# A two-layer network on one core: expert weights as the moving operand, a fill of the expert regions by the queue of SyncE, and first loads issued during the norms

## The diff under test

Every phase that follows a norm now takes that norm as a function, allocates the tensors of its first loads ahead of it, and the norm's SyncE program issues those loads behind its own. For the experts these are the router's weights, six of the 27 weight parts and the tables.

In the expert phase the weights are packed anew: a block's up and gate products have the token tile as the stationary operand and 341 hidden columns as the moving one (12 matmuls, where 36 of 128 columns stood). The hidden values then lie with tokens on the partitions, so three float32 transposes (`flip`) turn them in front of the down product. The pipeline runs one block further ahead. All 16 shared blocks come before the experts. The regions of the experts are filled with blank rows by nine transfers from DRAM to DRAM, issued by SyncE between the weight loads of the attention of layer 0; the nine blank writes of GpSimd are gone. The marks of the second choice are written by GpSimd in two halves, each behind the landing of its half of the first scatter. The rows that are read back at the end go to eight buffers (in the space of `xrow` and `wst`) without waiting for one another.

```diff
+                if early is not None:
+                    early(sp)
...
-FIRST = 12
+FIRST = TILES
+PIECES = ((0, 2 * HID0), (2 * HID0, 2 * HID0), (4 * HID0, HT * D))
+FAR = 1 << 20
+FILLS = [(r * REGION, REGION) for r in range(E0)] + [(E0 * REGION, P)]
...
-    POOL_TILES = (2, 5, 8, 11, 14)
+    POOL_TILES = (2, 3, 4, 6)
...
+        def piece(sp, q):
+            at0, n = PIECES[q % HT]
+            sp.dma_start(wst[:, q % NW, 0:n], w_dram[EXPERT[q // HT], :, at0:at0 + n]).then_inc(w_in[q % NW], 16)
+
+        def loads(sp):
+            with nc.allow_non_contiguous_dma(reason="a small table"):
+                sp.dma_start(wr32[:], wr_dram).then_inc(const_in, 16)
+            for q in range(NW):
+                piece(sp, q)
+            sp.dma_start(tab[:], tab_dram).then_inc(const_in, 16)
+            sp.dma_start(ztab[:].rearrange("p r t -> p (r t)"), ztab_dram).then_inc(const_in, 16)
+            sp.dma_start(ident32[:], eye_dram).then_inc(const_in, 16)
+            sp.dma_start(upper[:], upper_dram).then_inc(const_in, 16)
+
+        norm(loads)
...
+        def chosen(r, b):
+            if r:
+                return wst[:].rearrange("p q c -> p (q c)")[:, b * TPB * D:(b + 1) * TPB * D].rearrange(
+                    "p (t d) -> p t d", d=D)
+            return xrow[:, b * TPB:(b + 1) * TPB, 0:D].bitcast(F32)
...
-                sp.wait_ge(m["scat0"], 16 * TILES)
-                sp.wait_ge(m["scatz"], 16 * (E0 + 1))
-                sp.wait_ge(m["scat1"], 16 * TILES)
+                for i in range(4):
+                    sp.wait_ge(m[f"scat{i}"], 8 * TILES)
...
+                sp.wait_ge(m["w_lov"], NQ - len(POOL_TILES))
+                sp.wait_ge(m["w_lop"], len(POOL_TILES))
                 for b in range(B):
                     for r in range(2):
-                        if b:
-                            sp.wait_ge(m[f"z_add{r}"], b)
-                        sp.dma_start(zb[:, r], src[:, r, b]).then_inc(m[f"z_in{r}"], 16)
+                        sp.dma_start(chosen(r, b), src[:, r, b]).then_inc(z_in[r][b], 16)
...
-                pool.wait_ge(m["c_set"], 4)
+                pool.wait_ge(blank_in, 16 * len(FILLS))
                 pool.wait_ge(m["r_idx0"], 1)
                 for t in range(TILES):
                     pool.indirect_dma_start(xs_dram, bass.IndirectOffsetOnAxis(idx[:, 0, t:t + 1], 0), xrow[:, t],
-                                            None).then_inc(m["scat0"], 16)
-                pool.wait_ge(m["r_zero"], 1)
-                for e in range(E0 + 1):
-                    pool.indirect_dma_start(xs_dram, bass.IndirectOffsetOnAxis(zidx[:, e:e + 1], 0), zsrc[:],
-                                            None).then_inc(m["scatz"], 16)
+                                            None).then_inc(m[f"scat{t // 8}"], 16)
                 pool.wait_ge(m["r_idx1"], 1)
-                pool.wait_ge(m["r_meta1"], 1)
-                for t in range(TILES):
-                    pool.indirect_dma_start(xs_dram, bass.IndirectOffsetOnAxis(idx[:, 1, t:t + 1], 0), xrow[:, t],
-                                            None).then_inc(m["scat1"], 16)
+                for half in range(2):
+                    some = slice(half * 8, half * 8 + 8)
+                    pool.wait_ge(m[f"scat{half}"], 8 * TILES)
+                    pool.tensor_copy(xrow[:, some, D:D + 1], ztab[:, 1, some].unsqueeze(2)).then_inc(m["r_meta1"], 1)
+                    pool.tensor_copy(xrow[:, some, D + 1:D + 2].bitcast(F32),
+                                     gates[:, 1, some].unsqueeze(2)).then_inc(m["r_meta1"], 1)
+                    pool.wait_ge(m["r_meta1"], half * 2 + 2)
+                    for t in range(half * 8, half * 8 + 8):
+                        pool.indirect_dma_start(xs_dram, bass.IndirectOffsetOnAxis(idx[:, 1, t:t + 1], 0), xrow[:, t],
+                                                None).then_inc(m[f"scat{2 + half}"], 16)
                 for e in range(EB):
                     pool.wait_ge(m["y_out"], FIRST + e + 1)
...
-                    for dst, col in ((up, 0), (vp, KC * P)):
-                        for h in range(HT):
-                            for kc in range(KC):
-                                last = three(dst[i % 2][:, h * P:(h + 1) * P], lambda p: wcol(p, h, col + kc * P, P),
-                                             lambda p: xt[:, p, kc, e * P:(e + 1) * P] if kind == "s" else
-                                             xb[:, e % 3, p * KC + kc],
-                                             h == 0 and kc == 0, h == HT - 1 and kc == KC - 1)
+                    for dst, col in ((up, 0), (vp, HID0)):
+                        for kc in range(KC):
+                            for n, (p, q) in enumerate(((0, 0), (1, 0), (0, 1))):
+                                last = pe.matmul(dst[i % 2][:, 0:HID0],
+                                                 xt[:, p, kc, e * P:(e + 1) * P] if kind == "s" else
+                                                 xb[:, e % 3, p * KC + kc],
+                                                 wcol(q, kc * 2 * HID0 + col, HID0), start=kc == 0 and n == 0,
+                                                 stop=kc == KC - 1 and n == 2, skip_group_check=True)
                     last.then_inc(m["uv_full"], 1)
 
+                def flip(i):
+                    pe.wait_ge(m["h_ready"], i + 1)
+                    if i:
+                        pe.wait_ge(m["hl_r"], i)
+                    for h in range(HT):
+                        last = pe.transpose(ht[:, h * P:(h + 1) * P], hv[:, i % 2, h * P:(h + 1) * P], ident32[:])
+                    last.then_inc(m["t_full"], 1)
+
                 def down(i, wcol):
-                    pe.wait_ge(m["hh_r"], i + 1)
                     pe.wait_ge(m["hl_r"], i + 1)
                     if i >= 2:
                         pe.wait_ge(m["y_out"], i - 1)
                     for h in range(HT):
                         last = three(yp[i % 2][:, 0:D], lambda p: (hh, hl)[p][:, i % 2, h * P:(h + 1) * P],
...
-RANK_AT = 2
-META_AT = 8
-LO_EACH = (1, 1, 1, 1, 1, 2, 3, 4, 2, 2, 1, 1)
+RANK_AT = 1
+LO_EACH = (0, 0, 0, 0, 1, 2, 2, 2, 2, 2, 2, 2, 2, 2, 2)
...
+                    if half and new.n < len(FILLS):
+                        to, blank, filled = fill
+                        a, rows = FILLS[new.n]
+                        sp.dma_start(to[a:a + rows, :].rearrange("(p n) w -> p (n w)", p=P),
+                                     blank[:, 0:rows // P * ROW]).then_inc(filled, 16)
...
+        def loads(sp):
+            for i in range(3):
+                cols = slice(i * KQV, (i + 1) * KQV)
+                sp.dma_start(v32[:].rearrange("p a t e -> p (a t e)")[:, cols],
+                             w_dram[0, :, cols]).then_inc(w0_in[i], 16)
+            sp.dma_start(mask[:], mask_dram).then_inc(const_in, 16)
+            sp.dma_start(ident32[:], eye_dram).then_inc(const_in, 16)
+            for half in range(2):
+                sp.dma_start(beta[HALF[half]].rearrange("p g d -> p (g d)"),
+                             betas[half].to_broadcast([SEG, H0 // 2 * DH])).then_inc(const_in, 16)
+            sp.dma_start(at[:].rearrange("p a t e -> p (a t e)"), wo_dram).then_inc(wo_in, 16)
+
+        norm(loads)
...
+        def loads(sp):
+            sp.dma_start(w32[:], w_dram).then_inc(in_, 16)
+            for n, dst in (("cos", cos), ("sin", sin), ("qdec", qdec), ("kdec", kdec), ("rc", rc),
+                           ("kvmask", kvmask), ("dmask", dmask)):
+                sp.dma_start(dst[:], tabs[n]).then_inc(in_, 16)
+            sp.dma_start(rms_w[:], tabs["rms_w"].to_broadcast([P, D])).then_inc(in_, 16)
+
...
-            norm_phase(nc, "n1", ident, x, y, xt, load_x=t["x"], load_y=y_dram, rows=xrow[:].bitcast(F16))
...
+                      z_dram, t["eye32"], blank_in,
+                      lambda loads: norm_phase(nc, "n1", ident, x, y, xt, load_x=t["x"], load_y=y_dram,
+                                               rows=xrow[:].bitcast(F16), early=loads))
```

More of the change, by code:

```diff
@@ L74, in bcast, with norm_phase @@
     return ap.to_broadcast(list(shape))
-def norm_phase(nc, name, ident, x, y, xt, load_x=None, load_y=None, store=None, rows=None):
+def norm_phase(nc, name, ident, x, y, xt, load_x=None, load_y=None, store=None, rows=None, early=None):
     with ExitStack() as ctx:
@@ L320, in ffn_phase @@
         wst = ph.sb("wst", [P, 2, WC])
+        s1 = ph.sb("s1", [P, ht_n])
+        s3 = ph.sb("s3", [P, ht_n])
+        s2 = ph.sb("s2", [P, D])
+        w_in = [ph.sem(f"w_in{i}") for i in range(2)]
+        const_in = ph.sem("const_in")
+        def loads(sp):
+            for t in range(2):
+                sp.dma_start(wst[:, t, :], w_dram[t]).then_inc(w_in[t], 16)
+            sp.dma_start(s1[:], scales[0]).then_inc(const_in, 16)
+            sp.dma_start(s3[:], scales[1]).then_inc(const_in, 16)
+            sp.dma_start(s2[:], scales[2].to_broadcast([P, D])).then_inc(const_in, 16)
+        norm(loads)
```

(189 more changed lines are left out.)

219 lines of the change are left out of this document (65 added, 154 removed).

## The program it belongs to

```python
# x: (4, 512, 256); E, K = 8, 2; hidden H = 256 * 4 // 3 = 341
shared = silu(x @ sw1.T) * (x @ sw3.T) @ sw2.T
probs = softmax(x @ wr.T, axis=-1)
top_p, top_i = top_k(probs, 2); top_p = top_p / sum(top_p)
h = silu(x @ ew1[e].T) * (x @ ew3[e].T)          # for each expert e
out = shared + sum over the two chosen e of gate[e] * (h @ ew2[e].T)

# layer 0 attention: 16 heads of 128, memory in segments of 64, delta update, then x @ Wo
# layer 1 attention: 16 heads of 16, rotary, decay per head in chunks of 128, RMS norm
# layer 1 feed-forward: gate/up/down, 704 hidden, with a scale for each row
# between the stages: x = layernorm(x + layernorm-like scale of y)
```

## Where the time went without the edit

| what | value |
|---|---|
| median of three runs | 1787.11 us (1784.05 to 1792.99) |
| profiled execution | 1787.03 us |
| span of its core | 1785.2 us |
| TensorE matmul busy | 1303.1 us (73%) |
| VectorE busy | 965.2 us (54%) |
| ScalarE busy | 822.5 us (46%) |
| GpSimd busy | 639.0 us (36%) |
| mean granted clock of TensorE | 0.85 of full speed |

### One profiled run, no edit

One profiled execution on the slowest core, in us unless ns is written; L12 is line 12 of the kernel. 1 busy time (PEld: TensorE's weight loads), 2 busy tenths in 40 slices (PEclk: granted clock), 3 DMA queues, 4 the chain that ended last, 5 costly groups with the idle time before them and its releaser, 6 DMA issues. The chain is left out here.

```text
span 1785.2 us, 38568 instructions
## 1 busy us (share of the span) xinstructions
PE 1303.1 (73%) x14556; PEld 953.3 (53%) x14556; DVE 965.2 (54%) x2426; ACT 822.5 (46%) x1631; POOL 639.0 (36%) x554
## 2 busy tenths in 40 slices
PE   1599999999999999998226269999116666642993
PEld 1367667776677776676215257777113444431551
DVE  4466565656566655555366322222456777774336
ACT  5665555656555555554154212223154555535331
POOL 1353444444444423333134711111323444443501
PEclk9899999999999999999658679999555666655997
DMA  2200000000000000000313511110310000000101
GB/s 88 71 10 14 13 10 9 14 14 13 13 13 10 9 5 4 4 2 5 100 43 110 193 58 54 50 53 25 94 53 1 0 0 0 0 0 21 36 0 47
DMA packets 38049, 56.23 MB, mean 31 GB/s; under 512 B 7533, under 2 KB 30447, under 8 KB 37520
## 3 DMA queue, kind: packets, MB, share of 16 engines
q1 hardware_dynamic: 34064, 44.54, 8.2%
q0 software_dynamic: 3840, 9.66, 1.5%
HBM read 40.33 MB, written 14.76 MB: 31 GB/s over the span
## 5 line engine op out<-in xcount | busy, mean ns | idle before, releaser
L1330 PE MATMUL a_pj<-xt,a_w 128*128 128x512 f16 x768 | 190.6, 386 | 23.4 <-DMA a_beta<-betas 12.9
L1594 ACT ACTIVATE a_ms<-a_mem 128x516 f32<-128x516 f32 x112 | 67.4, 601 | 271.8 <-PE a_mem L1482 271.8
L1330 PEld LDWEIGHTS a_pj<-xt,a_w 128*128 128x128 f16 x768 | 65.8, 99 | 106.0 <-issue 27.6
L1709 DVE RECIPROCAL a_rdk<-a_numk 128x2 f32<-128x2 f32 x112 | 19.0, 170 | 190.7 <-PE a_numk L1467 190.1
L1300 POOL TENSOR_TENSOR a_sm<-a_sm,a_red 128x512 f32<-128x512 f32 x32 | 33.4, 1042 | 207.8 <-DVE a_red L1664 207.8
L973 DVE TENSOR_TENSOR f_hv<-f_vp,f_sil 128x384 f32<-128x384 f32 x55 | 30.6, 557 | 137.2 <-ACT f_sil L914 137.2
L1645 DVE SCALAR_TENSOR_TENSOR a_sg<-a_x,a_ee 128x512 f32<-128x512 f32 x128 | 100.1, 782 | 7.6 <-ACT a_ee L1560 7.2
L914 ACT ACTIVATE f_sil<-f_up 128x384 f32<-128x384 f32 x55 | 26.8, 488 | 161.6 <-PE f_vp L822 161.6
L808 POOL DMA_INDIRECT y_by_choice<-f_yb,f_xg x39 | 38.4, 984 | 175.2 <-ACT f_yb L931 175.2
L1295 POOL TENSOR_TENSOR a_vs<-a_v,a_vs 128x512 f16<-128x512 f32 x64 | 73.6, 1160 | 74.6 <-ACT a_v L1566 74.4
L2006 POOL TENSOR_TENSOR a_sds<-a_sd,a_sds 128x512 f16<-128x512 f32 x51 | 66.1, 1325 | 89.5 <-ACT a_sds L1978 89.5
(11 more groups left out here) (270 smaller groups left out, 3616.1 us busy)
## 6 DMA issues: line engine op xcount, KB each, us to landing
f_wst<-w_ffn SPq DMA_DIRECT2D x33, 384.0 KB, 4.7
f_xg<-x_by_expert SPq DMA_DIRECT2D x39, 130.0 KB, 2.1
a_wst<-w_attn SPq DMA_DIRECT2D x24, 192.0 KB, 2.4
f_zb<-y_by_choice SPq DMA_DIRECT2D x8, 512.0 KB, 4.3
x_first<-x_turned SPq DMA_DIRECT2D x4, 512.0 KB, 5.7
a_at<-wo_attn SPq DMA_DIRECT2D x1, 2048.0 KB, 12.3
y_attn<-a_yst SPq DMA_DIRECT2D x128, 16.0 KB, 1.5
y<-y_attn SPq DMA_DIRECT2D x4, 512.0 KB, 6.8
```

The costliest lines, as they stand in the source:

```text
L1330: last = pe.matmul(out, wa(i), xa(j), start=start and n == 0, stop=stop and n == 2, skip_group_check=True)
L1594: act.activation(ms[:, :, :, 0:DH + 1], mem[:, :, :, 0:DH + 1], ACT.Copy).then_inc(m["ms_r"], 1)
```

## Measured

New time over old: 0.925, so faster.

The kernel after takes 1653.8 us (median of four runs, 1651.2 to 1656.2) where the kernel before takes 1786.9 us beside it: ratio 0.925, 95% interval 0.922 to 0.928.

The account below looks back on a forecast made before the run. Three bounds in turn: GpSimd's 41 indirect writes, TensorE in the expert blocks, reading back the chosen rows. Terms of minus 39, 22, 14 and 21 and plus 3 sum to minus 93, so 1694 us, range 1664 to 1728.

Parts of the forecast that it names:

- Experts, forecast minus 39: In the 39 expert blocks: a block takes 3.9 us instead of 4.9, 1.0 less, so minus 39 us.
- Ahead of the experts, forecast minus 22: Before the experts: blanks go, second scatter stops waiting for VectorE, routing comes earlier; shared blocks and weights limit this: minus 22 us.
- Reading back, forecast minus 14: Reading back the chosen rows after the experts: separate buffers save 14 us.
- Early loads, forecast minus 21: Ahead of both attentions and the dense stage: early loads remove most of the 12.9 and 8.5 us waits: minus 21 together.
- Fills during attention, forecast plus 3: In the attention: the fills share the queue of its weights, which adds 3 us.
- The feared case, 1800 us: Each fill delays attention weight loads over 10 us in nine units, adding 90; experts start no earlier; any slowdown given 0.03.

## Review

### Why the prediction was wrong in size and right in direction

**Main cause.** The kernel fell from 1787 to 1654 us, and more than half of that, 69.5 us, came from the 39 expert blocks. A matmul whose weights are found by a register held TensorE about 91 ns, though its 128 columns need 56 (18 of them took 1.64 us in an expert block, 1.005 us at fixed addresses in a shared block of the same trace), and a gap of some 0.4 us stood ahead of each block's products. The change made 36 such products into 12 of 341 columns, which took 145 ns each with a register address as with a fixed one. With only the addresses fixed (the choice of expert left out), the old kernel took 1718 us instead of 1785, and a block 3.21 us instead of 4.92, as short as a new block of 3.28; with the wide products cut in three, the new one took 1720 instead of 1654. With the addresses fixed in the new kernel nothing changed (1654). So neither the weight loads nor the depth of the pipeline made the gain. The columns alone explain little of it: 36 x 128 = 4608 before, 12 x 341 = 4092 after. Why a register address costs time in a narrow product, no run shows.

On the fixed 56 ns, the Trainium skill ("TensorE: Matmul & The Clock Gate", section "Wait — 56ns, not 53.3ns?") states 55 to 56 ns between starts at 128 columns and full clock, and the trace agrees. The section "Back-to-back issue gap" of that page of the Trainium skill gives about 81 ns for a sustained stream of weight load and matmul at 128 columns; here such pairs at fixed addresses ran at 56 ns, and the measurement decides.

**Experts, forecast minus 39: mis-sized; minus 69.5 was measured.** This is the step that failed: the new block was priced at 3.9 us and took 3.28; 30 of the 39 us by which the forecast sum missed the two traces lie in these blocks. The forecast divided 4.9 us by the 49 matmuls of an old block and took 0.1 us as the price of any narrow one, where the old block had 36 at 91 ns, a gap of 0.4 us, and turns of under 60 ns. So it carried over 0.4 us for the four turns (the transposes of the gathered rows), and added 0.5 for the three flips (the float32 transposes of the hidden values) and 0.3 of gaps. Turns and flips have fixed addresses: in the new block they take 0.23 and 0.33 us, and the gap is gone. The 0.16 us for a flip was misread: it is the busy time of groups of four, mostly 0.60 to 0.66 us with the last one's full 0.27 in it, so that their starts lie 0.11 to 0.13 us apart in the old trace too. The products (1.7 forecast, 1.74 measured) and the down product (0.96 and 0.98) were right, and so was it that ScalarE and VectorE stay hidden. The block takes 1.64 us less than before, not 1.0; over the 38 intervals between 39 blocks that is some 24 of the 30 us missed. The rest is that the first result was written 17.2 us after the first turn instead of 21.1, and that the average new block, 3.19 us from result to result, is a little shorter than 3.28. Whoever had compared expert and shared blocks in the old trace would have seen the price of the register: same shapes, same clock, 1.64 against 1.005 us.

**Ahead of the experts, forecast minus 22: near, with details wrong.** 25.4 us were measured. GpSimd's writes do set the start: nine more of them put the first turn 13.7 us later and the kernel 13 us up, so the shared blocks and the weights, which were to hold the start back, did not. The first write left 26.9 us earlier, 16.7 beyond the earlier end of the attention, and not from routing one block sooner alone: before, GpSimd split its fifth weight part until 978.3 us and wrote from 978.5; after, its parts were done by 940 us and it waited 11.7 us for the indices until 951.6. From the first to the last write it took 54.6 us with the blanks and 45.9 without, 8.7 less, where about 12.7 were counted for the blanks. The second scatter was said to wait for VectorE in the old kernel; in the old trace it followed the last blank at the usual 0.30 us. Early loads have a part in the 25.4 too: with late loads the first turn came 15.9 us later, 5.7 more than the attention's start.

**Reading back, forecast minus 14:** 9.8 were measured, from the last result write to the last addition, 30.4 us before and 20.6 after. With separate buffers the eight reads were issued within 7.8 us (1143.8 to 1151.6) where that had taken 21.0, but no run tried the buffers alone.

**Early loads, forecast minus 21: right.** Loads put back to their own phases cost 27 us by the medians, 25 by the spans: 10.2 at the first attention, 7.8 at the second, 2.7 at the dense stage, which makes 20.7, and 4.7 more in between, at the experts. Between the old and the new kernel the stretches to the second attention and to the dense stage fell by more, by 17.4 us, so 7 of these have another source. Of them 3.2 lie between the last product of the second attention and the first weights of the dense stage: 54.5 us in the old kernel, 51.3 in the new one with late loads, 48.8 in the new one. The old kernel issued three loads of scales ahead of these weights, which left 1.3 us behind the first of them; the new one, also with late loads, issues the scales last. No run tried this order alone. Some 2 lie inside the second attention, from its first to its last product, which took 242.8 to 247.3 us in the seven traces without an edit to its work. The rest stays open.

**Fills during attention, forecast plus 3: nothing was measured.** From its first to its last value product the attention took 740.6 us before and 740.7 us after, while eight transfers of 2.2 MB, landing 9.6 us after issue, went through the same queue as its weights. The feared case, 1800 us, did not come: there is one fill in each of nine units of the attention, and a unit takes 51 us (816 us for 16).

### What to carry to other kernels

Where a loop picks its weights by a register, count the register-addressed matmuls and not only the columns: with the token tile stationary and the weights as a moving operand of 341 columns, the register cost nothing here. Before a mean time per instruction is carried over, split it by kind, and look for the same shape elsewhere in the trace. A busy time divided by its count holds the full length of the last instruction of each group, so take the distance between starts. Eight fills of 2.2 MB cost nothing measurable here, where they were issued between 39 and 407 us, at most one to a unit of the attention, and first needed at 952 us.

### What was not expected of the hardware

- A matmul of 128 columns with a register address takes about 91 ns from start to start with the register in the stationary operand and 89 ns with it in the moving one, as means over full blocks (single groups of 18 lie between 83 and 102 ns, and the moving ones are parts of 128, 128 and 85 columns); at a fixed address it is 56 ns (52 ns for the parts). With 36 of them in a row TensorE also stands some 0.4 us ahead of them; with 12 wide ones it doesn't.
- Down products of 256 columns, register-addressed as well, took 109 ns each in the new kernel and with fixed addresses (nine in 0.98 us), and 111 to 114 ns in the old one (nine in 1.00 to 1.03 us), so the register cost them little or nothing.
- Float32 transposes of 128x128 take 110 ns each from start to start in a steady block (three in 0.33 us).
